# Requesting the attention's local destinations ahead of the put of eight steps back, in a four-layer graph network

## The chip, the cores and the metric

One core of one Trainium2 chip runs the whole kernel. The metric is the device time of the kernel in microseconds. Engines are named as in the profile: PE (TensorE matmul), PEld (its weight loads), DVE (VectorE), ACT (ScalarE), POOL (GpSimd), SP (SyncE). "SPq" and "ACTq" are the queues of SyncE and ScalarE when they issue DMAs or handle registers.

## What is computed

Four graph layers on 6250 nodes with 128 features and 206,250 edges, each added to the node features `x` after a layer norm and a ReLU. The change lies in the second layer, an attention over the edges, whose destinations are sorted:

```python
q = q_all[dst];  k = k_all[src] + e;  v = v_all[src] + e      # e = edge_attr @ We.T
alpha = (q * k).sum(-1) * scale
ex = jnp.exp(alpha - segment_max(alpha, dst)[dst])
agg = segment_sum(v * (ex / segment_sum(ex, dst)[dst])[:, None], dst)
```

## The kernel before, in words

**Tiling.** Nodes lie in 49 windows of 128. Edges lie in tiles of 128; four tiles (`GR` = 4) whose edges end in one window make a group, and there are 451 groups (`GN`). The attention runs one group a step, as a pipeline written out by hand over all engines: every engine has its own loop over the steps and meets the others by semaphores. Four groups make a chunk of 16 tiles (`CH` = 16), 113 of them.

**One step.** POOL gathers the four tiles' source rows (line 833, four indirect DMAs a step). PE turns them (line 1625), multiplies them with the window's queries to scores (`s_row`), DVE takes the running maximum under a mask (line 1306), ACT takes the exponential, PE turns this (line 1605) and multiplies it with the gathered rows, and DVE adds the product to the running sums (line 1296, which counts `s_acc`). DVE's step k works on the scores of group k-1 and the sums of group k-4.

**The mask.** It says which edge belongs to which node of the window. DVE writes it a chunk at a time (`mask_rows(c)`, line 1244, which the trace shows as line 859, `R<-H,row`), right behind the scores of group 4c-3, from the chunk's local destinations, which SP requests with `load_rows(c)` (line 606: 512 KB, one bf16 row sent to all 128 partitions).

**Beside it.** In the same steps DVE, PE and ACT build the blocks of the third layer's adjacency (lines 856, 1383, 1701). ACT stores one such block every second step (`store_pairs_beside`, line 1847, 784 KB), through its own queue.

**SyncE's loop** (lines 667 to 682) runs one iteration k a step, eight ahead of the put that it makes. It loads group k's queries (`load_queries(k)`: lines 621, 624 and 627), then handles group g = k-8: `put_sums(g)` waits for `s_acc` at g+1 and puts the sums of g into DRAM (line 632). Every fourth iteration it also reads four window numbers into registers ahead of the queries (line 483) and four places ahead of the put (line 505, `load_places`), and requests the local destinations of chunk g/4+2. Every second iteration it loads edge attributes (line 613), every eighth the columns for the blocks (line 654). SP issues in the order of its program.

```python
def load_rows(c):
    if c >= 2:
        sp.wait_ge(s_mem, c - 1)
    rows = loc_p[c * CH:(c + 1) * CH, :].rearrange("(a j) e -> a (j e)", a=1)
    sp.dma_start(locrow[:, c % 2, :], rows.broadcast_to([P, CH * P])).then_inc(s_lr[c % 2], 16)
```

`load_rows(c)` waits for `s_mem` at c-1: the mask of chunk c-2 has been written, whose half of the buffer the new rows take.

Of the kernel before, what the change touches and what calls it, by code (L numbers as in the profile page):

```python
# [24 lines left out]
GR = 4  # L25
# [7 lines left out]
def gnn_kernel(nc, x, src, dst, ea, ew, w0, b0, g0, be0, wq, bq, wk, bk, wv, bv, we, wskip, bskip,  # L33
# [10 lines left out]
    GN = T // GR + W - 1  # L44
# [71 lines left out]
    with ctx:  # L116
# [364 lines left out]
        def load_windows(eng, first, n):  # L481

            return nc.values_load_multi_w_load_instructions(  # L483
                win[0:1, bass.ds(first, n)], engines=[eng], min_val=0, max_val=W - 1,
                skip_runtime_bounds_check_because="a count of at most W - 1 boundaries")[1]
# [17 lines left out]
        def load_places(first, n):  # L503

            return nc.values_load_multi_w_load_instructions(  # L505
                put[0:1, bass.ds(first, n)], engines=[ENG.SP], min_val=0, max_val=W + AR - 1,
                skip_runtime_bounds_check_because="a window's number, or one of the places after them")[1]
# [26 lines left out]
        def _(sp):  # L534
# [35 lines left out]
            for b in range(NBK):  # L570
# [6 lines left out]
                if b % 4 == 2 and 2 <= b // 4 < 2 + FG:  # L577

                    g = b // 4 - 2
# [21 lines left out]
# [7 lines that stand above are left out]
            def load_attrs(m):  # L608

                if m >= 4:  # L610
                    sp.wait_ge(s_use, 2 * m - 6)
                h = m % 2 * CH // 2
                sp.dma_start(G_att[m // 2 % 2][:, h:h + CH // 2, F + 1:FX],  # L613
                             ea_p[m * CH // 2:(m + 1) * CH // 2, :].rearrange("j (e a) -> e j a", a=ED)).then_inc(s_ea[m % 4], 16)

            def load_queries(k):

                if k >= AR:
                    sp.wait_ge(s_row, k - AR + 1)
                number = numbers[k % GR]  # L620
                sp.dma_start(queries[:, k % AR, :], q_d[:, bass.ds(number, 1), :].rearrange("p a c -> p (a c)")).then_inc(s_qw[k % AR], 16)  # L621

                extra = x_d.rearrange("i a (w n) -> (i a) w n", n=P)[:, bass.ds(number, 1), :].broadcast_to([XP, 3, P])
                sp.dma_start(extras[k % AR], extra).then_inc(s_qw[k % AR], 16)  # L624

                parts = ea_x[k].rearrange("r j e -> r (j e)").unsqueeze(0).broadcast_to([3, XP, GR * P])
                sp.dma_start(GX[:, k % AR, :], parts).then_inc(s_qw[k % AR], 16)  # L627

            def put_sums(k):

                sp.wait_ge(s_acc, k + 1)
                sp.dma_start(sums_d.rearrange("(w n) f -> n w f", n=P)[:, bass.ds(places[k % GR], 1), :].rearrange("n a f -> n (a f)"),  # L632
                             sums[:, k % AR, :]).then_inc(s_fl[k % AR], 16)
# [15 lines left out]
            def load_columns(i):  # L649

                o = columns_a if i < NPRE else columns2
                if i not in (0, 1, NPRE, NPRE + 1):
                    sp.wait_ge(s_wo, 4 * i - 4)
                sp.dma_start(o[:, i % 2], cols_d[:, :, 64 * i:64 * i + 64]).then_inc(s_pc[i % 2], 16)
# [12 lines left out]
            for k in range(STEPS + AHEAD):  # L667
                if k < GN:
                    if k % GR == 0:
                        numbers = load_windows(ENG.SP, k, GR)  # L670
                    load_queries(k)
                g = k - AHEAD
                if k % 8 == 6 and 2 <= (k + 2) // 8 < NPRE:
                    load_columns((k + 2) // 8)
                if g in range(GN):
                    if g % GR == 0:
                        places = load_places(g, GR)
                    put_sums(g)
                    if g % 4 == 0 and (g // 4 + 2) * GR < GN:
                        load_rows(g // 4 + 2)  # L680
                    if g % 2 == 1 and 2 * (g // 2 + 4) < GN:
                        load_attrs(g // 2 + 4)
            for k in range(AR):
# [1236 lines left out]
```

## Time and profile before

| | us |
|---|---|
| median of 3 runs | 5549.42 (5527.61 to 5551.05) |
| profiled execution | 5554.38 |
| its span, first to last instruction | 5552.8 |
| granted TensorE clock, mean of the span | 0.935 |

The profile is of one execution. Its page gives each engine's busy time and the chain of work that ended last; the trace behind it answers who waited for whom, what ran in a stretch, and how long each instruction took. The attention's steps run from 1263 to about 3590 us from the start of the span. DMA issues and register instructions of a queue (SPq, ACTq) have durations too, but are not counted as busy; a wait of a queue is listed on its own.

### The profile page before, as it was taken

What the parts mean: (1) busy time and instruction counts of PE and PEld (TensorE: products, weight loads), DVE (VectorE), ACT (ScalarE), POOL (GpSimd) and SP (SyncE); (2) the same over time, 40 slices, a digit from 0 to 9 for tenths busy, and PEclk for the clock granted to TensorE, in tenths of its full rate; (3) what the DMA queues carried; (4) which work ended last, traced back from release to release, by engine and by line L of the source; (5) the groups of instructions that cost most, each with busy time, mean ns of one, the idle gap of its engine ahead of it and who ended that gap; (6) DMA issues with size and microseconds to landing.
All of it is one profiled execution on the core that took longest, in us unless ns stands there. A gap on an engine that the chain in (4) does not pass through costs nothing.

```text
span 5552.8 us, 102659 instructions
## 1 busy us (share of the span) xinstructions
PE 4793.4 (86%) x38297; PEld 3481.8 (63%) x38297; DVE 3804.4 (69%) x6119; ACT 2157.5 (39%) x3962; POOL 2084.3 (38%) x2152
## 2 busy tenths in 40 slices
PE   1299999957998898888889889859999999699997
PEld 0276666726777777777777777625555554456665
DVE  4888888847777777777777777649999987410001
ACT  0166666634555555555555555522222210000001
POOL 4122210006777777777777777400000000001110
PEclk6599999978999999999999999979999999599998
DMA  7156665527888888888888788728888887156664
GB/s 218 61 180 212 212 205 198 171 99 189 221 212 216 217 216 211 216 218 218 214 212 214 207 214 218 208 100 291 302 290 298 298 295 306 57 172 206 205 205 119
DMA packets 1235747, 1154.86 MB, mean 208 GB/s; under 512 B 466831, under 2 KB 1148676, under 8 KB 1205876
## 3 DMA queue, kind: packets, MB, share of 16 engines
q1 hardware_dynamic: 779992, 802.55, 45.1%
q10 hardware_dynamic: 367775, 193.76, 12.3%
q0 software_dynamic: 87488, 151.98, 11.7%
q8 instruction: 310, 5.08, 0.4%
q14 instruction: 182, 1.49, 0.1%
HBM read 691.89 MB, written 468.81 MB: 209 GB/s over the span
## 4 chain that ended last, share of the span: by engine, by line
PE 48%; SPq 29%; DVE 10%; issue 5%; DMA 4%; POOL 3%; ACT 1%; DVEq 0%; POOLq 0%; ACTq 0%
PE psum L1383 46%; SPq L624 6%; SPq L627 5%; SPq L621 5%; SPq L505 4%; DVE R L856 4%; SPq L632 3%; DMA H<-local_dst_pairs 3%; SPq L483 2%; SPq L613 2%; DVE H L856 2%; DVE ACC L856 1%; SPq L606 1%; POOL R L784 1%; POOL G L833 1%
## 5 line engine op out<-in xcount | busy, mean ns | idle before, releaser
L1383 PE MATMUL psum<-R,HT 128*128 128x384 bf16 x6076 | 1084.6, 326 | 59.8 <-DVEq L1372 59.8
L1701 ACT ACTIVATE HT<-psum 98x512 f32<-98x512 f32 (+2 forms) x1527 | 979.8, 680 | 382.0 <-PE psum L1383 308.3
L1383 PE MATMUL psum<-R 128*128 128x98 bf16 (+3 forms) x6858 | 981.0, 281 | 70.3 <-DVE R L856 27.8
L1701 ACT ACTIVATE H<-psum 128x512 f32<-128x512 f32 (+1 forms) x752 | 448.9, 597 | 1494.6 <-PE psum L1605 797.5
L833 POOL DMA_INDIRECT G<-gather_table,cols_pc x908 | 866.9, 955 | 422.0 <-issue 271.9
L833 POOL DMA_INDIRECT H<-gather_table,cols_pc x896 | 856.7, 956 | 286.2 <-issue 265.9
L1383 PEld LDWEIGHTS psum<-R,HT 128*128 128x128 bf16 x6076 | 566.9, 97 | 383.6 <-DVEq L1372 60.1
L1383 PE MATMUL psum<-R,ACC 128*98 128x128 bf16 x10752 | 787.7, 222 | 0.0
L1383 PEld LDWEIGHTS psum<-R,ACC 128*98 128x98 bf16 x10752 | 750.8, 127 | 0.3
L1383 PEld LDWEIGHTS psum<-R 128*128 128x128 bf16 (+1 forms) x6858 | 568.0, 111 | 226.2 <-issue 36.9
L856 DVE TENSOR_TENSOR R<-ACC,G 128x2048 bf16<-128x2048 bf16 x592 | 620.6, 1097 | 118.1 <-PE psum L1383 113.3
L818 POOL DMA_DIRECT2D node_sums<-G x148 | 131.5, 889 | 1503.3 <-ACT G L1701 1459.9
L856 DVE TENSOR_TENSOR HT<-HT,psum 128x512 f32<-128x512 f32 (+1 forms) x949 | 608.5, 654 | 98.2 <-PE psum L1383 95.2
L856 DVE TENSOR_TENSOR ACC<-ACC,psum 128x1568 bf16<-128x1568 bf16 (+1 forms) x673 | 613.9, 967 | 0.0
L1383 PE MATMUL psum<-R,l 128*128 128x512 f32 (+2 forms) x1413 | 601.8, 517 | 8.3 <-DMA R<-attr_parts 5.9
L841 POOL DMA_INDIRECT l<-gather_table,nidx x74 | 69.8, 943 | 1093.8 <-PE psum L1383 934.9
L1383 PE MATMUL psum<-ACC,l 128*128 128x512 f32 (+1 forms) x962 | 429.4, 581 | 51.9 <-DMA l<-gather_table,nidx 46.6
L1306 DVE CUSTOM_DVE_ANT_0 R<-psum,R,att 128x512 f32<-128x512 f32 x451 | 337.7, 749 | 173.7 <-PE psum L1383 170.6
L859 DVE TENSOR_SCALAR G<-iota,mcol 128x128 f32<-128x128 f32 x148 | 42.1, 285 | 565.0 <-PE psum L1383 565.0
L1383 PE MATMUL psum<-H 128*128 128x139 f32 x1792 | 284.1, 304 | 129.0 <-DVE H L1296 129.0
L1383 PE MATMUL psum<-G,H 128*128 128x139 f32 x1816 | 275.7, 295 | 107.1 <-DVE H L1296 102.9
L859 DVE TENSOR_SCALAR R<-H,row 128x2048 bf16<-128x2048 bf16 x113 | 88.1, 780 | 377.9 <-DMA H<-local_dst_pairs 377.9
(237 smaller groups left out, 5964.2 us busy)
## 6 DMA issues: line engine op xcount, KB each, us to landing
weighted_blocks<-HT ACTq DMA_DIRECT2D x224, 784.0 KB
adjacency_blocks<-HT SPq DMA_DIRECT2D x74, 1568.0 KB, 5.7
ACC<-weighted_blocks SPq DMA_DIRECT2D x37, 3136.0 KB, 11.3
R<-weighted_blocks SPq DMA_DIRECT2D x37, 3136.0 KB, 10.8
HT<-adjacency_blocks SPq DMA_DIRECT2D x50, 1568.0 KB, 6.6
H<-local_dst_pairs SPq DMA_DIRECT2D x113, 512.0 KB
weighted_blocks<-H SPq DMA_DIRECT2D x72, 784.0 KB
R<-attr_parts SPq DMA_DIRECT2D x451, 99.0 KB
```

Of the source, the lines that this page charges most:

```text
L505: return nc.values_load_multi_w_load_instructions(put[0:1, bass.ds(first, n)], engines=[ENG.SP], min_val=0, max_val=W + AR - 1, skip_runti ...
L621: sp.dma_start(queries[:, k % AR, :], q_d[:, bass.ds(number, 1), :].rearrange("p a c -> p (a c)")).then_inc(s_qw[k % AR], 16)
L624: sp.dma_start(extras[k % AR], extra).then_inc(s_qw[k % AR], 16)
L627: sp.dma_start(GX[:, k % AR, :], parts).then_inc(s_qw[k % AR], 16)
L632: sp.dma_start(sums_d.rearrange("(w n) f -> n w f", n=P)[:, bass.ds(places[k % GR], 1), :].rearrange("n a f -> n (a f)"), sums[:, k % AR, ...
L818: pool.dma_start(agg_d[l][bass.ds(first, P), :], node_s[:, b % 2, :], accum_op=ALU.add).then_inc(s_pd, 16)
L833: pool.indirect_dma_start(out=slot(p)[:, 0:F], out_offset=None, in_=table, in_offset=edge).then_inc(s_g[p // GR % 8], 16)
L856: return v.tensor_tensor(o, a, b, op)
L859: return v.tensor_scalar(o, a, s1, s2, op0, op1)
L1306: v.tensor_tensor_reduce(out=masked[:, p % 3, :], in0=psum[:, 3, :], in1=penalty[:, p * GR // CH % 2, at:at + GR, :].rearrange("p j e -> p ...
L1383: return nc.tensor.matmul(o, lhs_t, rhs, start=start, stop=stop)
L1701: return nc.scalar.activation(o, a, f, **kw)
```

## The change

In SP's loop the request of the local destinations (`load_rows`) moves ahead of three things in the same iteration: the read of the four places (line 505), the wait for `s_acc` and the put (line 632). It keeps its own wait for `s_mem`, its chunk number, and its iteration; how many instructions there are stays the same.

```diff
                 g = k - AHEAD
                 if k % 8 == 6 and 2 <= (k + 2) // 8 < NPRE:
                     load_columns((k + 2) // 8)
+                if g in range(GN) and g % 4 == 0 and (g // 4 + 2) * GR < GN:
+                    load_rows(g // 4 + 2)
                 if g in range(GN):
                     if g % GR == 0:
                         places = load_places(g, GR)
                     put_sums(g)
-                    if g % 4 == 0 and (g // 4 + 2) * GR < GN:
-                        load_rows(g // 4 + 2)
                     if g % 2 == 1 and 2 * (g // 2 + 4) < GN:
                         load_attrs(g // 2 + 4)
```

## Rows read from the trace of the kernel before

**Rows 1.** The page: busy time by engine, and the chain that ended last.

```profile
PE 4793.4 (86%) x38297; PEld 3481.8 (63%) x38297; DVE 3804.4 (69%) x6119; ACT 2157.5 (39%) x3962; POOL 2084.3 (38%) x2152
PE 48%; SPq 29%; DVE 10%; issue 5%; DMA 4%; POOL 3%; ACT 1%; DVEq 0%; POOLq 0%; ACTq 0%
```

**Rows 2.** Attention as one stretch: length, busy by engine, granted clock, DMA share, GB/s.

```profile
1263.00:3590.00 2327.00, 2057.62 (x19322) 1781.87 (x19323) 1743.26 (x3548) 1275.43 (x2701) 1723.28 (x1804) 0.96 0.82 213
```

**Rows 3.** Waits in the attention: waiter <- releaser: total us, times, longest.

```profile
DVE R L859 <- DMA H<-local_dst_pairs: 377.9, 108, 10.0
...
PE psum L1383 <- DVE H L1296: 230.0, 99, 8.8
```

**Rows 4.** The same of SyncE's own queue: its longest wait in the attention.

```profile
SPq L632 <- DVE H L1296: 13.3, 6, 3.9
```

**Rows 5.** The chain of waits from 2303 to 2345 us, by line.

```profile
by line: SPq L624 24.0%; SPq L627 15.8%; SPq L621 13.3%; SPq L505 12.6%; SPq L632 10.7%; issue 9.4%; SPq L483 5.1%; SPq L613 4.2%; PE psum L1383 2.0%; SPq L606 2.0%; SPq L654 1.4%
```

**Rows 6.** SyncE's instructions by line: xcount: ns min/median/max, first and last start.

```profile
L621 SPq DMA_DIRECT2D R<-window_queries x451: 337/345/3112, 1272.0 to 3555.6; - x151
...
L624 SPq DMA_DIRECT2D l<-window_query_extras x451: 879/927/1984, 1272.6 to 3557.3; - x151
...
L627 SPq DMA_DIRECT2D R<-attr_parts x451: 712/729/1816, 1273.7 to 3558.8; - x151
...
L632 SPq DMA_DIRECT2D attention_sums<-H x451: 332/363/2042, 1299.7 to 3581.5; - x151
...
L613 SPq DMA_DIRECT2D G<-attr_pairs x114: 393/424/1910, 1263.3 to 3560.8; - x114
...
L606 SPq DMA_DIRECT2D H<-local_dst_pairs x113: 327/417/2130, 1262.5 to 3551.5; - x113
...
L483 SPq TENSOR_LOAD <-win x113: 1039/1051/3575, 1270.5 to 3544.2; - x113
...
L505 SPq TENSOR_LOAD <-put x113: 1054/2317/4267, 1296.8 to 3574.7; - x113
```

**Rows 7.** Timeline, 2027 to 2068 us: start, us, queue or engine, line, what.

```profile
2027.91 0.33 ACTq L1847 DMA_DIRECT2D weighted_blocks<-HT  x1
...
2033.24 0.42 SPq L606 DMA_DIRECT2D H<-local_dst_pairs  x1
...
2036.60 0.32 ACTq L1847 DMA_DIRECT2D weighted_blocks<-HT  x1
...
2037.31 1.23 SPq L621 DMA_DIRECT2D R<-window_queries  x1
...
2038.56 0.75 DVE L859 TENSOR_SCALAR R<-H,row 128x2048 bf16<-128x2048 bf16 x1 [3.77 <-DMA H<-local_dst_pairs]
...
2038.73 1.50 SPq L624 DMA_DIRECT2D l<-window_query_extras  x1
...
2048.00 0.32 ACTq L1847 DMA_DIRECT2D weighted_blocks<-HT  x1
...
2067.52 0.32 ACTq L1847 DMA_DIRECT2D weighted_blocks<-HT  x1
```

**Rows 8.** SyncE's register reads as the chain shows them, in order of time.

```profile
2030.66 1.98 SPq L505
...
2048.55 4.15 SPq L505
...
2068.35 3.58 SPq L483
...
2093.44 1.35 SPq L505
```

**Rows 9.** POOL's gathers: ns min/median/max; then idle before them: releaser, us, times.

```profile
L833 POOL DMA_INDIRECT G<-gather_table,cols_pc x908: 938/944/1428, 1262.7 to 3555.5; - x182
...
  issue: 537.8, 1764
...
  PE psum L1383: 32.3, 39
```

## The prediction

> **What bounds the kernel now.** Read the page first: PE is busy 86% of the span, and yet SyncE's queue is 29% of the chain that ended last [rows 1]. A queue that computes nothing should not be there, so the second view is the stretch it sits in, the attention: 2327 us, PE busy 2058 of them, the clock near its upper level (0.96 of 2.4 GHz) [rows 2]. The change touches nothing else; what lies outside this stretch stays.
>
> Third, who waits there. DVE waits for the local destinations 108 times in 113 chunks, 377.9 us, 3.5 us each; PE then waits for DVE's sums, 230.0 us, which is the same stall handed on [rows 3]. This looks like a late request, and the change makes the request earlier. Before crediting it, ask why it is late: because SP waited for `s_acc` at the put, or because SP had not got there yet. SP's own waits answer: at the put it waits 6 times, 13.3 us in the whole attention [rows 4]. The wait that the request stood behind almost never holds it. What holds it is SP's own work: in the chain from 2303 to 2345 us the lines of SPq and the gaps between its instructions ("issue") are 98% [rows 5].
>
> So one cycle of four steps is a list that SP works off. From the first read of the places (line 505) to the last it is (3574.7 - 1296.8) / 112 = 20.3 us. By medians, four times the query loads and the put are 4 x (0.345 + 0.927 + 0.729 + 0.363) = 9.5, two attribute loads 0.8, the row request 0.4, the two register reads 1.05 and 2.32: 14.1 us [rows 6]. The gaps, 9.4% [rows 5], are 1.9. About 4.3 us are left: small register steps, and instructions that took more than their median. The timeline shows when they do: behind ACT's stores, of which there are two a cycle. After the store at 2036.60, line 621 takes 1.23 and line 624 takes 1.50, 1.46 us above their medians [rows 6, 7]. A register read is held even longer: after the stores at 2027.91, 2048.00 and 2067.52 the read in progress or next ends at 2032.6, 2052.7 and 2071.9, 4.4 to 4.7 us behind the store each time [rows 7, 8]. Against 1.35 us for line 505 with no store near, and 1.05 for line 483, these reads lost 0.63, 2.80 and 2.53 us [rows 6, 8]. The mean of the four cases is 1.9 us a store.
>
> **The change part by part.**
>
> The move. Nothing is added or removed: 111 requests of 0.42 us (chunks 2 to 112) stay in the same iterations. Each now passes the read of the places (2.32 us median, 1.35 at best), the put (0.36) and some 0.3 us of register steps and gaps: it is issued 2.0 to 3.0 us earlier in SP's list, at the median 3.0. Its own wait, `s_mem` at c-1, stands for a mask written three and more steps back; it holds nothing, since the same wait at the old place shows none. Queued behind the request now are the read and the put, later by 0.42 us. Who waits for the put is DVE eight groups on, through `s_fl`; no such wait is in the trace, so this costs nothing.
>
> What the earlier request buys in a cycle: DVE gets the mask's rows 3.0 us earlier in SP's list, and its wait of 3.5 us would shrink if SP's list were not the pace. But the next request comes when SP has done the next 20.3 us of its list, whatever DVE does, and SP does not wait for DVE or PE. So DVE runs 3.0 us closer behind SP, once, and then waits for the rows as before. Cost per cycle: 0. The wait of [rows 3] should stay near 3.5 us each; that is the heart of the forecast.
>
> The end. Behind the last chunk there is no further request, and the steps left run at the pace of PE and DVE. There the shift of 3.0 us comes out once: -3 us. What could eat it: the 512 KB now enter SP's queue directly behind the three query loads and no longer after a read of 2.3 us in which that queue drained. From issue to mask it took 5.3 us (2033.24 to 2038.56) [rows 7]; a later landing shifts DVE back but not the cycle, so the end term lies between 0 and -3.
>
> The stalls behind ACT's stores. These can change, because stores follow ACT's steps, ACT follows DVE, and DVE follows the row request: with 3.0 us of shift the stores meet other instructions of SP. One store comes 3.4 us after the request (2033.24, 2036.60); it met line 613 and cost 1.46, and will now meet lines 624 and 627 of the same iteration. The other comes 4.7 to 5.3 us ahead of the old request and now catches line 505. It will meet the list 2 to 3 us further up: at line 483 or line 621. No row of before shows this arrangement. Bounds: if the window numbers' read has already begun, the second store costs about what the mildest case did, 0.63 in place of 1.9 us, -1.3 a cycle; if it comes just ahead of that read it costs 2.53 and what the DMA issue beside it loses, some 0.6, 3.1 in place of 1.9: +1.2 a cycle. I take 0, between the two, since the cases on both sides lie within the scatter of where stores fall.
>
> The sum: 5554.4 - 3 = 5551 for an execution like the profiled one. That execution is 5 us (0.1%) above the median of the runs, so the median goes to 5549.4 - 3 = 5546 us.
>
> **The rivals.**
>
> 1. *The list gets shorter or the wait goes: faster.* For it: DVE's 377.9 us [rows 3], and the mild landing of the second store. If the request alone were the matter, 108 x 3.0 = 324 us would go, to 5225. But POOL stands close behind: a gather is 0.944 us and 537.8 / 1764 = 0.305 us of issue, so 1804 gathers need 2253 us; they take 2294 now (1262.7 to 3556.4) [rows 9]. POOL can give 41 us and becomes the bound there: 5549 - 41 = 5508 us, for which SP's list must get 0.4 us a cycle shorter. Against it: SP's waits of 13 us. The Trainium skill speaks for this rival: "DMA: Bandwidth & Descriptors", section "Issuing engines are not separate DMA queues", says that the sequencer's time to start a DMA is usually small beside the DMA itself; by that rule the rows' wait would be the transfer's, and asking earlier would take it off. The chain's SPq shares disagree with that rule here.
>
> 2. *A store falls just ahead of the window read: slower.* Mechanism: line 483 is a register read, as line 505, and follows line 613 closely. Now it is 3.5 us clear of the second store; the shift takes most of that away. Price 3.1 in place of 1.9 us. It shows from the point where the store is issued less than about half a microsecond ahead of the read's start; caught in half of the cycles: 0.5 x 1.2 x 111 = +67, so 5549 - 3 + 67 = 5613 us. Against it: if half of the other cycles gain, it nets out.
>
> 3. *The change does not do what it says.* The wait that it names holds SP 6 times. Then what moves is the read and the put, and the result is the forecast's.
>
> **How the numbers follow.** The forecast (with rival 3) gets 0.5: 5546, by itself 5525 to 5574. Rival 1 gets 0.27, cut at 5508 by POOL; a few microseconds more are possible, as POOL runs ahead of PE. Rival 2 gets 0.23, at 5613 and below. Leaving out a tenth on each side gives 5502 to 5605. A measurement of this kernel tells no less than about 0.5%, 28 us, from no change; both rivals are beyond that at their full price, so faster 0.27, same 0.5, slower 0.23.
>
> **What would show it.** Right: the wait of DVE line 859 for `local_dst_pairs` stays at about 108 times and 3 to 4 us each; SP's waits in the attention stay under 30 us; the distance from one line 505 to the next stays 20.3 us; the end of the attention moves by 3 us or less. Line 505's median, now behind the request, falls from 2.32 towards 1.35 or 1.05, and what it loses appears at lines 621, 624 and 483. Rival 1: POOL's idle time for PE goes and gathers follow each other at 1.25 us throughout, PE waits for gathers in place of sums. Rival 2: line 483's median rises from 1.05 towards 3 us. The prediction would be wrong in its mechanism if SP's durations turn out to be elastic, that is if SP was paced by something that the earlier request relieves; then the cycle shortens though its instructions are the same.

## The result and the profile after

The changed kernel takes 5520.35 us, the median of 11 runs (5515.29 to 5524.18), against 5547.25 for the kernel before in the same comparison: a ratio of 0.996 (95% interval 0.9946 to 0.9973), so 22 us less by the ratio and 27 by the medians. That is inside the band of 0.5% that the prediction called "same", and inside its range, but it is a gain, seven to nine times the 3 us of the forecast, and 5520 lies below the 5525 to 5574 that the forecast gave for itself. The profiled execution takes 5523.25 us, its span 5521.7, 31.1 us less than before.

The chain of the page that ended last, and the attention as one stretch (columns as in [rows 2]):

```profile
PE 44%; POOL 32%; issue 11%; DVE 8%; DMA 2%; ACT 1%; SPq 1%; DVEq 0%; POOLq 0%; ACTq 0%
```

```profile
1263.00:3590.00 2327.00, 2060.30 (x19439) 1731.23 (x19439) 1761.48 (x3566) 1296.15 (x2732) 1724.67 (x1804) 0.98 0.83 217
```

SyncE's queue, 29% of the chain before [rows 1], is 1% now, and POOL has taken its place. The same window of the chain as in [rows 5] has no line of SPq left:

```profile
by line: POOL H L833 40.9%; POOL G L833 37.0%; issue 23.9%
```

The waits in the attention (waiter, releaser, total us, times, longest), and then SyncE's own wait at the put:

```profile
PEld psum L1625 <- DMA H<-gather_table,cols_pc: 214.1, 137, 3.8
...
DVE R L859 <- DMA H<-local_dst_pairs: 176.5, 77, 4.9
...
PE psum L1625 <- DMA G<-gather_table,cols_pc: 117.6, 85, 12.4
PE psum L1625 <- DMA H<-gather_table,cols_pc: 113.7, 88, 2.9
...
PE psum L1383 <- DVE H L1296: 17.0, 18, 1.8
```

```profile
SPq L632 <- DVE H L1296: 10.5, 5, 3.9
```

DVE's wait for the rows has gone from 378 to 177 us, and from 108 to 77 chunks [rows 3]. PE hardly waits for DVE's sums any more (230 to 17 us); it waits for gathers instead. POOL itself (columns as in [rows 9]):

```profile
L833 POOL DMA_INDIRECT G<-gather_table,cols_pc x908: 940/944/1463, 1263.3 to 3536.7; - x182
...
  issue: 548.1, 1798
...
  PE psum L1383: 1.5, 5
```

From the first gather to the end of the last there are 2274.3 us (3536.7 + 0.9 - 1263.3), where there were 2293.7 [rows 9]. The gathers need all of it: POOL is busy 1724.67 us for 1804 of them, 0.956 each, and with 0.305 of issue behind each that is 2275 us. POOL's waits for PE, 32 us before, are 1.5 now. Where the 31 us of the span came from can be read at the end of the attention. Line 1296, the last of its steps on DVE, starts for the last time at 3551.5 in place of 3581.0:

```profile
L1296 DVE SCALAR_TENSOR_TENSOR H<-H,att,psum x451: 345/353/361, 1292.8 to 3551.5; 128x139 f32<-128x139 f32 x151
```

Of these 29.5 us, 19 are POOL's shorter run, and 11 are its lead over PE: the last sums started 25 us behind the end of the last gather and start 14 us behind it now. The rest of the kernel keeps its time to within 2 us.

SyncE's own instructions (columns as in [rows 6]):

```profile
L505 SPq TENSOR_LOAD <-put x113: 1033/2095/4716, 1298.7 to 3545.2; - x113
...
L606 SPq DMA_DIRECT2D H<-local_dst_pairs x113: 336/662/1557, 1263.1 to 3516.7; - x113
...
L621 SPq DMA_DIRECT2D R<-window_queries x451: 337/350/2272, 1272.8 to 3524.5; - x151
```

One cycle, from one read of the places to the next, is (3545.2 - 1298.7) / 112 = 20.06 us, 0.28 less than before. The list has the same instructions and SP waits as little as before, so they must take less time; added up from the timeline, they take 17.1 us a cycle in place of 17.4. To see which, line 621 has to be taken apart by its place in the cycle, which a median over all 451 hides.

The granted clock rose too, from 0.96 to 0.98 in the attention. It is not the cause: a run below has this order at 0.95, under the kernel before, and still takes 5529.9 us.

### The profile page after: what moved, and what is told of

It reads as the page before. It is cut to its first block, busy times and chain, and to the rows that moved or that the text cites. A ratio compares the mean times of both kernels' runs of the same rounds, so it can differ in the third digit from the quotient of the medians.

```text
span 5521.7 us, 102659 instructions
## 1 busy us (share of the span) xinstructions
PE 4769.4 (86%) x38297; PEld 3416.7 (62%) x38297; DVE 3814.1 (69%) x6119; ACT 2161.7 (39%) x3962; POOL 2085.0 (38%) x2152
## 4 chain that ended last, share of the span: by engine, by line
PE 44%; POOL 32%; issue 11%; DVE 8%; DMA 2%; ACT 1%; SPq 1%; DVEq 0%; POOLq 0%; ACTq 0%
PE psum L1383 43%; POOL G L833 15%; POOL H L833 15%; DVE R L856 3%; DVE H L856 2%; POOL R L784 1%; DVE lns L862 1%; SPq L550 1%; ACT HT L1701 1%; PE psum L1505 1%; DMA ACC<-node_sums 1%; POOL ACC L790 0%; DVE ACC L856 0%; DVE H L897 0%; ACT R L1701 0%
## 5 line engine op out<-in xcount | busy, mean ns | idle before, releaser
L1383 PE MATMUL psum<-R,ACC 128*98 128x128 bf16 x10752 | 775.1, 220 | 0.0
L1383 PEld LDWEIGHTS psum<-R,ACC 128*98 128x98 bf16 x10752 | 736.3, 125 | 0.1
L1701 ACT ACTIVATE R<-psum 128x512 f32<-128x512 f32 (+1 forms) x477 | 282.6, 595 | 277.7 <-PE psum L1625 260.6
L1383 PEld LDWEIGHTS psum<-G,R 128*98 128x98 bf16 x2880 | 226.8, 124 | 166.4 <-issue 111.4
L1701 ACT ACTIVATE R<-R,att 128x512 f32<-128x512 f32 x451 | 321.7, 713 | 0.0
```

The lines of the kernel that those rows point to most:

```text
L1383: return nc.tensor.matmul(o, lhs_t, rhs, start=start, stop=stop)
L1701: return nc.scalar.activation(o, a, f, **kw)
```

## The experiments

Three theories stood against each other. **A**: SyncE's list is the pace, and the move changed what its instructions cost, because ACT's stores and other DMAs hold them up in a different way. **B**: the request was late, and each microsecond earlier counts until POOL bounds. **C**: the wait for the sums at the put held the request.

**The request past the put alone.**

```diff
                         places = load_places(g, GR)
+                    if g % 4 == 0 and (g // 4 + 2) * GR < GN:
+                        load_rows(g // 4 + 2)
                     put_sums(g)
-                    if g % 4 == 0 and (g // 4 + 2) * GR < GN:
-                        load_rows(g // 4 + 2)
```

> The request of the local destinations stands between the read of the places (line 505) and the put (line 632): it passes the put alone, 0.7 us of SyncE's list. Theory A (SyncE's list is the pace; what the move changed is which of its instructions ACT's stores hold up, and the gain of the changed kernel came from cheaper landings): the landings hardly shift, so the time stays within 10 us of the kernel before, 5540 to 5555. Theory B (the request was simply late, each microsecond earlier counts until POOL is the bound): a share of the gain in proportion, 0.7 of 3.0 us, about -6 us. Theory C (the wait for the sums at the put was what held the request): the whole gain, about 5520.

Measured: 5518.3 us, ratio 0.9954 (0.9938 to 0.9971): the whole gain. The figures of A and B missed, C's came true. Yet C is not what happened, as SyncE's wait at the put and DVE's wait for the rows show:

```profile
SPq L632 <- DVE H L1296: 13.4, 5, 3.9
```

```profile
DVE R L859 <- DMA H<-local_dst_pairs: 254.0, 106, 4.7
```

SP waits at the put as long as before (13.3 us, [rows 4]); there was no wait to escape. That 0.7 us of the list gives as much as 3.0 us is explained by what caps both: the cycle is (3541.9 - 1294.2) / 112 = 20.07 us, and POOL bounds (PE waits for gathers here too).

```profile
L505 SPq TENSOR_LOAD <-put x113: 1347/2737/4215, 1294.2 to 3541.9; - x113
```

**The request at the top of the iteration**, ahead of the window read and the query loads (the diff is against the changed kernel).

```diff
             for k in range(STEPS + AHEAD):
+                c = (k - AHEAD) // 4 + 2
+                if k >= AHEAD and k % 4 == 0 and c * GR < GN:
+                    load_rows(c)
                 if k < GN:
...
-                if g in range(GN) and g % 4 == 0 and (g // 4 + 2) * GR < GN:
-                    load_rows(g // 4 + 2)
```

> The request stands at the top of the iteration, ahead of the read of the window numbers (line 483) and of the three query loads as well: some 4 us earlier in SyncE's list than in the changed kernel. Theory A: the landings shift again, by another 4 us, and the time can go either way, anywhere from 5515 to 5580; the sum of SyncE's durations in the attention moves with it. Theory B: POOL stays the bound, 5520 or a few us less, DVE's wait for the rows (176 us in the changed kernel) goes to nearly nothing.

Measured: 5593.6 us, ratio 1.0084 (1.0062 to 1.0107). Slower, with the request earlier than in any other order. B cannot say this, and A's own figure, up to 5580, was missed as well. The cycle is (3634.5 - 1294.8) / 112 = 20.89 us, and DVE waits for the rows as it did at first:

```profile
L505 SPq TENSOR_LOAD <-put x113: 1057/2090/4215, 1294.8 to 3634.5; - x113
...
L483 SPq TENSOR_LOAD <-win x113: 1034/1071/4645, 1268.6 to 3608.2; - x113
```

```profile
DVE R L860 <- DMA H<-local_dst_pairs: 377.6, 96, 10.3
```

Line 483's mean, added up from the timeline, is 1.88 us here and 1.10 in the kernel before: the stores now catch the window read, as rival 2 had it, at another place of the request. In 58 of 111 cycles a store is issued during this read or at most 5 us ahead of it, where it was 7 before; the other reads take 1.05 us.

**ACT's stores one step later**, in both orders.

```diff
-                if k % 2 == 1 and (k - 5) // 2 in range(PRE_CH):
-                    store_pairs_beside((k - 5) // 2)
+                if k % 2 == 0 and (k - 6) // 2 in range(PRE_CH):
+                    store_pairs_beside((k - 6) // 2)
```

> The kernel before with ACT's block stores issued one step later (same stores, same order of SyncE's list, the request behind the put). They now fall some 4.3 us further down SyncE's list. Theory A: the time changes although the request does not move, by 10 us or more in either direction. Theory B: within 5 us of the kernel before, since the request is as late as it was.

> The changed kernel with ACT's block stores one step later. Theory A: the gain over the kernel before changes in size, it may be gone (5520 to 5560). Theory B: stays at 5520 within 5 us, POOL bound.

Measured: in the order before 5592.1 us, ratio 1.009 (1.0073 to 1.0107); in the changed order 5529.9, ratio 0.9973 (0.9955 to 0.9991). Moving something on another queue, with SyncE's program untouched, costs the kernel before some 50 us. The two register reads of that run:

```profile
L505 SPq TENSOR_LOAD <-put x113: 879/1365/4328, 1296.4 to 3630.5; - x113
...
L483 SPq TENSOR_LOAD <-win x113: 1041/1344/4052, 1269.9 to 3598.6; - x113
```

The places' median fell and the windows' rose; the cycle is 20.84 us. In the changed order it is (3554.9 - 1295.1) / 112 = 20.18:

```profile
L505 SPq TENSOR_LOAD <-put x113: 887/1042/4597, 1295.1 to 3554.9; - x113
```

With the stores there, the same move of the request is worth 62 us (5592.1 to 5529.9), 0.66 us a cycle, more than twice what it is worth with the stores in their old place. B's "within 5 us" fell twice, and A's "10 us or more" came true.

**One gather in four left out**, in both orders, to take POOL off the bound.

```diff
+                if p % GR == 3 and p >= 8 * GR:
+                    continue
                 edge = bass.IndirectOffsetOnAxis(ap=idx_c[:, p:p + 1], axis=0)
...
-                    t.wait_ge(s_g[k % 8], 64 * (k // 8 + 1))
+                    t.wait_ge(s_g[k % 8], 64 + 48 * (k // 8))
```

> The kernel before, with the fourth gather of every group left out from group 8 on (those edges' source rows are stale, the attention's result is wrong). POOL then needs 15.0 us for a cycle of four steps in place of 20.0 and cannot be the bound. Theory A: SyncE's list stays the pace, a cycle stays 19.8 to 20.4 us, DVE waits for the rows in nearly every chunk. If the list's durations come from DMA traffic in general, they fall with POOL's share of it, to 19 us or less.

> The changed kernel with the same gathers left out. The difference to the kernel before with them left out is the difference of the two lists with no POOL bound. Theory A: the cycle stays near 20 us, 0 to 0.6 us shorter than in the other order, and DVE waits for the rows about 110 times instead of 77. Theory B (the earlier request relieved the pace, and POOL alone bounds the changed kernel): the cycle falls to what PE needs, about 17.4 us, some 290 us off the time.

Measured: 5544.7 us in the order before (ratio 0.9979, 0.9953 to 1.0004: no change with a quarter of the gathers gone) and 5446.3 in the changed order (0.981, 0.9778 to 0.9841). The places' reads of the order before, then of the changed order:

```profile
L505 SPq TENSOR_LOAD <-put x113: 1060/2525/4251, 1294.7 to 3563.6; - x113
```

```profile
L505 SPq TENSOR_LOAD <-put x113: 1032/1041/4307, 1295.8 to 3472.6; - x113
```

The cycles are (3563.6 - 1294.7) / 112 = 20.26 and (3472.6 - 1295.8) / 112 = 19.44 us. DVE still waits for the rows in nearly every chunk of the changed order:

```profile
DVE R L861 <- DMA H<-local_dst_pairs: 308.6, 104, 6.0
```

So SyncE's list is the pace in both (A), and an earlier request did not free it (B). B's 17.4 us for PE was too low, since PE is busy 1921.5 of the 2100 us from 1340 to 3440 in the second run, 17.8 us a cycle; 19.44 is above that too. POOL's traffic is not what stretches the list either: with a quarter of the gathers gone SyncE's durations add up to 17.3 us a cycle in the order before, where they were 17.4. But A's own figure missed: the cycles differ by 0.82 us, not by 0 to 0.6. The read of the places, 2.5 us at the median before, is 1.04 at the median when it stands behind the request (its longest is still 4.3).

**Small stores**, in both orders: 1 of 16 parts from the fifth store on, and the third layer then reads the first block in place of the ones not stored.

```diff
-                sp.dma_start(BW_load[i % 2], bw_d[i].rearrange("q (d w) c -> (q d) (w c)", d=2)).then_inc(s_al[i % 2], 16)
+                sp.dma_start(BW_load[i % 2], bw_d[i if i >= NPRE else 0].rearrange("q (d w) c -> (q d) (w c)", d=2)).then_inc(s_al[i % 2], 16)
...
-                act.dma_start(bw_d[c // 4][HB * (c % 4):HB * (c % 4 + 1)].rearrange("q m c -> m q c"),
-                              staged[c % 3].rearrange("m (q c) -> m q c", c=P)).then_inc(s_bst[c % 3], 16)
+                n = 1 if c >= 4 else HB
+                act.dma_start(bw_d[c // 4][HB * (c % 4):HB * (c % 4) + n].rearrange("q m c -> m q c"),
+                              staged[c % 3].rearrange("m (q c) -> m q c", c=P)[:, 0:n]).then_inc(s_bst[c % 3], 16)
```

> The kernel before, with ACT's block stores cut from 16 to 1 of their 16 parts from the fifth on (98 packets in place of 1568; the third layer then reads the first block for all of those, so its result is wrong). Theory A: without these stores SyncE's list needs about 16.5 us a cycle, no longer paces, and POOL is the bound: 20.0 us a cycle, the attention 30 to 40 us shorter, SyncE's medians at 621 to 632 stay and its long cases go, line 505 near 1.35, and DVE's wait for rows nearly goes. Theory B: the request stays late, DVE still waits 3.5 us a chunk, and the cycle stays at 20.3 us.

> The changed kernel with the same small stores. Theory A: same as the kernel before with small stores within 5 us, since the place of the request no longer matters when SyncE's list is short. Theory B: 20 to 30 us less than the kernel before with small stores.

Measured: 5515.6 us (0.9927, 0.9904 to 0.9949) and 5519.2 (0.9941, 0.9918 to 0.9963). With the request as late as ever, the kernel before is 34 us faster, a little more than the change brought, and in the changed order there is nothing left to gain. DVE's wait for the rows and SyncE's at the put in the order before, then SyncE's in the changed order:

```profile
DVE R L859 <- DMA H<-local_dst_pairs: 15.9, 5, 4.3
```

```profile
SPq L632 <- DVE H L1296: 340.2, 172, 5.5
```

```profile
SPq L632 <- DVE H L1296: 431.3, 247, 5.3
```

SP now runs ahead and waits at the put. Its durations sum to 14.2 us a cycle in one order and 13.3 in the other, so two things hold the list up. The stores are about 3 us of it (17.4 before). Another 0.9 us goes with the order when the stores are nearly gone. About 0.34 of it is in line 505, which takes 1.35 us behind the query loads and 1.04 behind the request:

```profile
L505 SPq TENSOR_LOAD <-put x113: 1042/1354/3827, 1294.6 to 3537.1; - x113
```

```profile
L505 SPq TENSOR_LOAD <-put x113: 1032/1038/1059, 1295.8 to 3537.5; - x113
```

and 0.4 in one of the four query loads. Line 621 by its iteration in the cycle (1 is the one behind the request, 4 the one with both register reads), median and mean in us, added up from SyncE's timeline over some 105 cycles of each run:

```
iteration            1            2            3            4
before           0.34 / 0.53  1.52 / 1.53  0.34 / 0.42  0.34 / 0.46
after            0.34 / 0.61  0.54 / 0.71  0.35 / 0.67  0.34 / 0.36
past the put     0.34 / 0.49  0.75 / 0.91  0.34 / 0.54  0.34 / 0.39
before, small    0.34 / 0.39  0.61 / 0.89  0.34 / 0.35  0.34 / 0.34
after, small     0.34 / 0.35  0.44 / 0.49  0.34 / 0.36  0.34 / 0.34
```

The load of iteration 2 stands right behind an attribute load (line 613), and the sixth DMA issue behind the request in the kernel before. There it was held 1.2 us a cycle, of which 0.3 (median) to 0.55 (mean) stay with small stores; the prediction had no term for that part.

The rest is ACT's store, which the timeline shows issued half a microsecond ahead of this load (median). Counted over 111 cycles: with a store at most 3 us ahead the load takes 1.62 us at the median in the kernel before (95 cycles), and 0.66 with the last store over 5 us ahead (12). In the changed kernel it is 1.05 in 26 cycles and 0.53 in 85. So about half of what this load gained is that the store no longer falls there. It falls later in the list: at most 3 us ahead of the load of iteration 3 in 45 cycles, where it was 7, and that load's mean rose from 0.42 to 0.67.

**What holds that load.** Three more runs, POOL relieved as above. First the order that passes the put alone, then two in the order before: the request's bytes cut to a quarter, and the attribute load issued an iteration later.

```diff
-                sp.dma_start(locrow[:, c % 2, :], rows.broadcast_to([P, CH * P])).then_inc(s_lr[c % 2], 16)
+                n = CH * P // 4 if c >= 2 else CH * P
+                sp.dma_start(locrow[:, c % 2, 0:n], rows[:, 0:n].broadcast_to([P, n])).then_inc(s_lr[c % 2], 16)
```

```diff
-                    if g % 2 == 1 and 2 * (g // 2 + 4) < GN:
+                    if g % 4 == 2 and 2 * (g // 2 + 3) < GN:
+                        load_attrs(g // 2 + 3)
+                    if g % 4 == 3 and 2 * (g // 2 + 4) < GN:
                         load_attrs(g // 2 + 4)
```

> The request between the read of the places and the put, with the fourth gather of a group left out from group 8 on as before (attention's result wrong), so that POOL does not bound. It measures the list of this order: the order before took 20.26 us from one read of the places to the next, the changed order 19.44. If passing the put is the whole effect, 19.4 to 19.6. If the read of the places matters as much (it frees SyncE from 0.3 us behind the query loads), between the two, 19.7 to 20.0.

> The order before, POOL relieved as before, and each request of the local destinations from chunk 2 on cut to a quarter of its bytes (128 KB, still 128 packets' worth of partitions; the rest of the mask is stale, the attention's result wrong). The query load two iterations behind the request (line 621) takes 1.44 us at the median in that order, and 0.99 in the changed one, where 0.34 is free of stalls. If SyncE is held there because the 512 KB request is still being worked off, it falls towards 0.4 us and the cycle by 1 us to about 19.2. If the attribute load just ahead of it (line 613) is the cause, it stays near 1.4 and the cycle near 20.2.

> The order before, POOL relieved as before, and the attribute load of the iteration behind the request (line 613, every fourth iteration) issued one iteration later. If the attribute load is what the next query load is held by, line 621 of the second iteration behind the request falls from 1.44 to 0.35 us and that of the third rises from 0.34; if the row request's bytes are the cause, the second stays over 1 us. Cycle 19.2 to 20.2 us.

Measured, line 505 of the three in this order:

```profile
L505 SPq TENSOR_LOAD <-put x113: 1052/2035/4276, 1294.7 to 3515.9; - x113
```

```profile
L505 SPq TENSOR_LOAD <-put x113: 1056/1854/3862, 1294.2 to 3524.1; - x113
```

```profile
L505 SPq TENSOR_LOAD <-put x113: 1057/1952/4205, 1297.3 to 3657.2; - x113
```

Cycles of 19.83, 19.91 and 21.07 us (times 5514.8, 5509.4 and 5637.8). Passing the put alone shortens the list by 0.43 us, passing the read too by 0.82, "between the two" as expected. The 0.43 is soft: the two executions of that run lie 41 us apart (5494.3 and 5535.3), and the trace is of the faster; by the medians of the times it is 0.27. With POOL as the bound the cycle came down by 0.28 and no more in both orders, so they look alike: this is the likely reason why the first experiment gave the whole gain. In the order past the put the request is never held (0.33 us, median and mean, against 0.42 and 0.63 in the order before).

A quarter of the bytes brings the query load of iteration 2 from 1.44 to 1.10 at the median, neither to 0.4 nor left at 1.4, and both expected cycles (19.2 and 20.2) missed. The bytes have a part at most: a store also falls at most 3 us ahead of this load in fewer cycles (80 in place of 94), and where it does the load takes 1.40 in place of 1.58. The attribute load is the nearer cause: issued one iteration later, it lets that load fall to 0.34, and the load behind its new place goes from 0.34 to 1.75. There it is held without a store as well, 1.56 us at the median in the 52 cycles with the last store over 5 us ahead. The stall went with the attribute load and grew, 0.8 us a cycle in all, above the expected 19.2 to 20.2; why it grew is open.

**Both attribute loads together, ahead of the window read**, in the order before, nothing left out.

```diff
-                    if g % 2 == 1 and 2 * (g // 2 + 4) < GN:
-                        load_attrs(g // 2 + 4)
+                    if g % 4 == 3:
+                        for m in (g // 2 + 3, g // 2 + 4):
+                            if 2 * m < GN:
+                                load_attrs(m)
```

> A whole kernel with nothing left out: the order before (request behind the put), but both attribute loads of a cycle are issued in the same iteration, back to back and just ahead of the read of the window numbers (line 483), where the one of the iteration behind the request stood just ahead of a query load that took 1.52 us for 0.34. Theory A in its present form (SyncE's list is the pace, and a query load right behind an attribute load is what is held): line 621 behind the request falls to 0.35 us, the read of the window numbers takes a part of it back, the list gets 0.3 us or more a cycle shorter, POOL becomes the bound, and the time is 5515 to 5530 with the request as late as before. If the place of the request itself is what matters, it stays at 5540 to 5550. Since ACT's stores meet the list elsewhere, a result above 5560 is possible (one in five).

Measured: 5623.4 us, ratio 1.0155 (1.0127 to 1.0184). Both figures missed; the case above 5560, given one in five, came. The load of iteration 2 fell to 0.34 us, but the register read did not absorb what was moved ahead of it:

```profile
L483 SPq TENSOR_LOAD <-win x113: 1040/1047/3462, 1270.5 to 3615.3; - x113
...
L613 SPq DMA_DIRECT2D G<-attr_pairs x114: 402/695/3632, 1263.1 to 3633.6; - x114
```

The window read stayed at 1.05 us; the second attribute load was held behind the first (1.32 us at the median, the first 0.42; mean of both 1.02 us, was 0.53), and the query load behind the read took 1.08 in place of 0.34. The list got longer, 20.99 us. What an attribute load costs its successors was not hidden by the read.

## Why the prediction was right or wrong

**What bounds the kernel: right.** SyncE's list was the pace, and its wait at the put was not. Taking a quarter of the gathers away changed nothing in the kernel before; making ACT's stores small took 34 us off it. The rival "the change does not do what it says" holds for the wait: it was 13.3 us before and 10.5 after.

**"Cost per cycle: 0": wrong, and this is the step that failed.** The distance from read to read was to stay 20.3 us and became 20.06; DVE's waits were to stay at 108 times 3.5 us and became 77 times 2.3. The argument "the next request comes when SP has done its list" is sound, but it took the list's length as given. The order is part of its length: 0.9 us a cycle with small stores, 0.82 with full stores and POOL relieved, 0.66 with the stores a step later. The prediction priced only where the two stores fall (-1.3 to +1.2 for the second) and took the middle. It had no term for what the instructions do to each other without stores. The rows had the clue: line 621's median of 0.345 with a maximum of 3.112 [rows 6], and a query load of 1.23 us [rows 7] that was booked wholly on a store. Taken by place in the cycle, every fourth load was held by 1.2 us, some 1 us of it by a store and 0.3 without one.

**Where the stores fall: wrong in direction.** The premise was that the stores follow the request, 3.0 us up SyncE's list. In the changed kernel POOL is the pace, and the first store mostly moved down the list, from ahead of the load of iteration 2 to ahead of that of iteration 3. The second still meets line 505: a store falls during it or at most 5 us ahead in 108 of 111 cycles, where it was 101. With the request moved and POOL relieved, a store is again at most 3 us ahead of iteration 2's load in 95 cycles, so that POOL is the pace seems to be what moved it.

**That the time stayed near the forecast is luck.** POOL's bound cut off most of a gain that the forecast did not have.

**The cap of rival 1: right, and it set the size.** POOL was said to give at most 41 us, with a few more from its lead over PE. The 41 is a slip of the sum: it took the median of a gather, 0.944 us, for all 1804, where the mean is 1723.28 / 1804 = 0.955 [rows 2]. With it the gathers need 2273 us and POOL can give 20. It gave 19, and the lead 11. With a quarter of the gathers left out, the same change was worth 98 us (5544.7 to 5446.3). The likeliest case should have been rival 1 at this smaller price.

**The rule weighed beside it: not borne out.** The Trainium skill has it in "DMA: Bandwidth & Descriptors", section "Issuing engines are not separate DMA queues": the time on the sequencer is "usually small relative to the DMA itself". For one request that is so here, 0.42 us of issue against 5.3 from issue to mask [rows 7]. But it would have made the rows' wait the transfer's, and the request at the top of the iteration is the test: earlier than ever, and 0.8% slower than the kernel before.

**Rival 2: a real mechanism, absent here.** The window read kept its 1.05 us median in the changed kernel (1.10 mean, then 1.11). It was caught with the request at the top (mean 1.88) and with the stores a step later (1.82 and 1.75). Its condition, a store less than half a microsecond ahead, was too narrow: the held read of [rows 8] had its store 0.83 us ahead, and at the top the 41 reads with a store 1 to 5 us ahead took 2.42 us at the median.

**Line 505's median** was to fall towards 1.35 or 1.05; it fell to 2.10 only. It did reach 1.04 with POOL relieved. SyncE's durations add up to 16.5 us a cycle there, and to 17.1 in the changed kernel, where POOL sets the pace: they stretch with the pace, and SP still hardly waits. This is the elasticity that the prediction named as a sign of being wrong. Whether the stores' places adjust themselves to the pace was not tested and stays open; the runs show only that SP waits at the put as soon as the stores are small.

**The end term** of -3 us cannot be told apart within the 11 us by which the last sums moved closer to the last gather.

## What to carry to other kernels

When an issuing queue is the pace, its order is not neutral: take each line's duration by its place in the loop, not as one median, before calling a reorder free. Look for the second bound close behind the first; it decides how much of a gain can be seen (27, 62 or 98 us for one and the same move here). And test an "earlier is better" by going further: the next step in the same direction was the slowest order of all that moved the request.

## What the runs showed of the hardware

SyncE's instructions are held by ACT's DMA of 784 KB although it is on another queue: cutting it to a sixteenth took 3 us a cycle of four steps off SyncE's durations, for two such stores. A read of four registers on SyncE takes 1.04 to 1.05 us right behind the issue of the row request or of an attribute load, 1.35 right behind the last of the three query loads, and up to 4.7 with a store near (issued 1.0 us ahead of it). The issue of a query load (line 621) right behind that of the attribute load (128 partitions, 40-byte pieces) takes 0.44 to 1.75 us at the median in place of 0.34, by the order; what sets the size was not found.
